# An attention kernel for recommendation, written anew: history turned on VectorE and regrouped by DMA, in steps of 20 batch rows

### What does this kernel compute?

```python
D = 256; A = 64; S = 50; B = 512; H = 4; HD = D // H
qe = jnp.broadcast_to(query[:, None, :], history.shape)
act_in = jnp.concatenate([qe, history, qe - history, qe * history], axis=-1)
h = prelu(act_in @ W1.T + b1, a1)            # 1024 -> 64
h = prelu(h @ W2.T + b2, a2)                 # 64 -> 64
scores = (h @ W3.T + b3)[..., 0]             # 64 -> 1
scores = jnp.where(mask, scores, neg_inf)
interest = jnp.einsum('bs,bsd->bd', softmax(scores), history)
q = (query @ Wq.T + bq).reshape(B, H, 1, HD)
k = (history @ Wk.T + bk).reshape(B, S, H, HD).transpose(0, 2, 1, 3)
v = (history @ Wv.T + bv).reshape(B, S, H, HD).transpose(0, 2, 1, 3)
logits = jnp.where(mask, jnp.einsum('bhqd,bhkd->bhqk', q, k) / sqrt(HD), neg_inf)
mha = jnp.einsum('bhqk,bhkd->bhqd', softmax(logits), v).reshape(B, D) @ out_w.T + out_b
z = jnp.concatenate([interest, mha], axis=-1) @ Wo.T + bo
z = layernorm(z) * ln_w + ln_b
return prelu(z, ao)
```

### Which lines change?

The kernel is written anew; the reference and the host's layout of the inputs stay. A step has 20 batch rows (four groups of five, 1,000 history rows), and there are 25 such steps and one of 12 rows, all written out without hardware loops.

- History is loaded with two adjacent history rows per partition (25 pairs of a batch row on 25 partitions). VectorE turns it in 32 x 32 blocks into `flip`; 16 DMAs per step, each of 32 partitions x 2 KB, regroup the blocks from `flip` into `hT`, which has three buffers. TensorE and ScalarE take no part in it.
- The query is spread on ScalarE (`qn`, eight copies a step) to the layout of `hT` before VectorE multiplies the two.
- The second layer has one matmul for each half of `h1` with a weight that stands twice side by side (64 x 128), so each sum is made twice; ScalarE evicts both as one relu with the scale +1 on one side and -1 on the other, and the third layer's weight carries the slope. VectorE's second PReLU falls away.
- Masks are added by two bf16 matmuls into the bank of the logits, to which the scores are accumulated too; one masked minimum, one exponential and one reciprocal serve both branches. The normalisation is applied to the pooled sums.
- The output is finished in five blocks of up to 120 rows, on VectorE but for a power on GpSimd.

```diff
+    G = 4
+    J = 2
+    SJ = S // J
+    E = 5
+    T = 32
+    K = P // T
+    NF = B // (G * E)
+    NS = NF + 1
+    RING = 6
+    SLOTS = C * J * G * T
...
+        hist = sb("hist", [P, RING, G, J, D])
+        flip = sb("flip", [P, 2, K, SLOTS])
+        hT = sb("hT", [P, 3, K, C, J, G, T])
+        qhT = sb("qhT", [P, 2, K, C, J, G, T])
+        qn = sb("qn", [P, 2, C, K, G, T])
...
         @block.sync
+            def load(n):
...
+                at_least(sp, pool_done, n - RING + 1)
...
+            def shuffle(n):
+                sp.wait_ge(flipped, J * (n + 1))
+                at_least(sp, layer2, n - 2)
+                for j in range(K):
+                    for i in range(K):
+                        sp.dma_start(hT[j * T:(j + 1) * T, n % 3, i, :, :, :, :].rearrange("p c j g t -> p (c j g t)"),
+                                     flip[i * T:(i + 1) * T, n % 2, j, :]).then_inc(shuffled[n % 3], 16)
...
+            for n in range(3, NS):
+                shuffle(n)
+                if n + RING - 3 < NS:
+                    load(n + RING - 3)
...
         @block.tensor
-            def turn(q, k, r, it, groups=(0, 1)):
...
+            def first_layer(n):
+                wait_shuffled(pe, n)
+                at_least(pe, h1_sum, n - 1)
+                into = bank[FIRST + n % 2]
+                for i in range(2 * C):
+                    c = i % C
+                    if i >= C:
+                        pe.wait_ge(qhT_ready, C * n + c + 1)
+                    x, slot = (hT, n % 3) if i < C else (qhT, n % 2)
+                    for j in range(J):
+                        ins = mm(into[j * A:(j + 1) * A, :], w1T[:, i, :],
+                                 view(x, slot * K * SLOTS + c * J * G * T + j * G * T, [(T, G), (SLOTS, K), (1, T)]),
+                                 i == 0, i == 2 * C - 1)
+                ins.then_inc(layer1, 1)
+
+            def second_layer(n):
+                w = per_set(n) * SJ
+                pe.wait_ge(h1_ready, n + 1)
+                at_least(pe, h2_ready, n)
+                for j in range(J):
+                    side = slice(j * A, (j + 1) * A)
+                    ins = mm(bank_view(SECOND + j, 0, [(P, G), (1, w)]), w2T[side, :, :].rearrange("p r a -> p (r a)"),
+                             view(h1, 0, [(P, G), (1, w)], A, j * A))
+                ins.then_inc(layer2, 1)
+
+            def logits_of(n):
+                into, e = LOGITS + n % 2, per_set(n)
+                at_least(pe, masked, n - 1)
                 for c in range(C):
+                    for g in range(G):
+                        mm(bank[into][32 * g:32 * g + 32, 0:J * P], kq[:, c, n * G + g, :],
+                           view(hT, (n % 3) * K * SLOTS + c * J * G * T + g * T, [(G * T, J), (SLOTS, K), (1, T)]),
+                           c == 0, False)
...
+                    mm(valid, to_row[:, :], view(mask_b, n * S, [(SJ, J), (0, E), (1, SJ)], GB), False, False)
+                    mm(valid, not_row[:, :], same_b[:, :], False, False)
...
+            def scores_of(n):
...
+                for g in range(G):
+                    ins = mm(bank_view(LOGITS + n % 2, 0, [(P, J), (1, w)], 32, 32 * g),
+                             (w3_x if n < NF else w3_last)[:, :],
+                             view(h2, g * P, [(G * P, J), (1, w)]), False, True)
+                ins.then_inc(scores, 1)
...
+            def pool_rows(n):
+                rows_ = per_set(n) * SJ
+                pe.wait_ge(p_placed, n + 1)
+                for j in range(J):
+                    for g in range(G):
+                        ins = mm(bank[SOFT][32 * g:32 * g + 32, D:2 * D], p_w[0:rows_, j, g, :],
+                                 hist[0:rows_, n % RING, g, j, :], j == 0, j == J - 1)
+                ins.then_inc(pool_done, 1)
...
+            def step(n):
...
+                if here(0):
+                    first_layer(n)
...
+                if here(1):
+                    scores_of(n - 1)
...
+                if here(2):
+                    pool_rows(n - 2)
...
+                if here(0):
+                    logits_of(n)
...
+                if here(0):
+                    second_layer(n)
...
+                if here(2):
+                    turn_pooled(n - 2)
                 if here(1):
+                    turn_p(n - 1)
...
         @block.scalar
+            def spread_query(n):
+                e_n = per_set(n)
+                at_least(act, qhT_ready, C * (n - 1))
+                pieces = [(e, i, max(e * SJ, i * T), min((e + 1) * SJ, (i + 1) * T))
+                          for e in range(e_n) for i in range(K) if max(e * SJ, i * T) < min((e + 1) * SJ, (i + 1) * T)]
+                for e, i, r0, r1 in pieces:
+                    ins = act.copy(view(qn, ((n % 2) * C * K + i) * G * T + r0 - i * T,
+                                        [(K * G * T, C), (T, G), (1, r1 - r0)]),
+                                   view(qT, n * GB + e, [(B, C), (e_n, G), (0, r1 - r0)]))
+                ins.then_inc(qn_ready, 1)
+
+            def activate2(n):
...
+                act.activation(view(h2, 0, [(P, G * J), (1, w)]), bank_view(SECOND, 0, [(512, J), (P, G), (1, w)]),
+                               ACT.Relu, bias=b2_s[:, :], scale=side_of[:, 0:1]).then_inc(h2_ready, 1)
...
         @block.vector
+            def flip_blocks(n):
+                dve.wait_ge(ld_hist[n % RING], 16 * (n // RING + 1))
+                if n >= 2:
+                    wait_shuffled(dve, n - 2)
+                for j in range(J):
+                    dve.transpose(view(flip, (n % 2) * K * SLOTS + j * G * T, [(J * G * T, C), (SLOTS, K), (1, G * T)]),
+                                  view(hist, (n % RING) * G * J * D + j * D, [(T, C * K), (J * D, G), (1, T)])
+                                  ).then_inc(flipped, 1)
+
+            def times_query(n, c):
+                at_least(dve, layer1, n - 1)
+                dve.wait_ge(qn_ready, n + 1)
+                wait_shuffled(dve, n)
+                dims = [(SLOTS, K), (G * T, J), (1, G * T)]
+                dve.tensor_tensor(view(qhT, (n % 2) * K * SLOTS + c * J * G * T, dims),
+                                  view(hT, (n % 3) * K * SLOTS + c * J * G * T, dims),
+                                  view(qn, ((n % 2) * C + c) * K * G * T, [(G * T, K), (0, J), (1, G * T)]),
+                                  ALU.mult).then_inc(qhT_ready, 1)
...
+            def step(n):
...
+                if here(-2):
+                    flip_blocks(n + 2)
+                if here(-1) and n > 0:
+                    times_query(n + 1, 0)
                 if here(0):
+                    add_query(n)
+                    prelu1(n)
...
                 if here(1):
+                    mask_rows(n - 1)
...
+                if here(-1):
+                    times_query(n + 1, 1)
                 if here(1):
+                    invert_sums(n - 1)
```

More of the change, by code:

```diff
@@ L38, in at_least @@
 def at_least(engine, semaphore, count):
-    if isinstance(count, int) and count <= 0:
+    if count <= 0:
         return
@@ L114, in rec_kernel @@
+        rows_b = sb("rows_b", [P, 3, D])
+        bo_b, lnw_b, lnb_b = (rows_b[:, i, :] for i in range(3))
         w1_n = sb("w1_n", [P, 4, C, A])
@@ new lines, in rec_kernel @@
+        mix_done, mix_kept, b_mix_done, b_mix_ready = (
+            sem("mix_done"), sem("mix_kept"), sem("b_mix_done"), sem("b_mix_ready"))
+        flipped, qn_ready, qhT_ready = sem("flipped"), sem("qn_ready"), sem("qhT_ready")
+        shuffled = [sem(f"shuffled{k}") for k in range(3)]
+        layer1, h1_sum, h1_ready = sem("layer1"), sem("h1_sum"), sem("h1_ready")
+        layer2, h2_ready = sem("layer2"), sem("h2_ready")
+        scores, masked, exped, recips = sem("scores"), sem("masked"), sem("exped"), sem("recips")
@@ L239, in _ @@
+            for r in range(2):
+                load_weight(query_n[:, 2 * r:2 * r + 2, :], query[r * B // 2:(r + 1) * B // 2, :], ld_query[r])
+            load(0)
+            load_weight(wqT[:, :, :], wq_t, ld_wq)
+            load_weight(wk_n[:, :, :], wk, ld_wk)
+            load(1)
+            shuffle(0)
+            load(2)
+            shuffle(1)
+            load(3)
+            shuffle(2)
+            load_weight(outw_n[:, :, :], out_w, ld_late)
             load_weight(woT[:, :, :], wo_t, ld_late)
-            for r in range(2):
-                load(1, 1, r)
@@ L254, in _ @@
[L254 to L262, removed]
-            sp.wait_ge(stored, 16 * (BB - 1))
+            for n in range(4, RING):
+                load(n)
+            for n in range(3, NS):
+                shuffle(n)
+                if n + RING - 3 < NS:
+                    load(n + RING - 3)
@@ L369, in _ @@
-            inverse_deviation(BB)
+            pool.memset(minus_half[:, :], -0.5).then_inc(half_made, 1)
+            pool.wait_ge(half_made, 1)
+            for t in range(NB + 1):
+                side = slice(0, (BLOCKS[t][1] - BLOCKS[t][0]) * GB if t < NB else R_LAST)
```

(224 more changed lines are left out.)

1041 lines of the change are left out of this document (399 added, 642 removed).

### Where does the old version spend its time?

How to read it: one execution, slowest core, us unless ns; L and a number is a source line. 1 busy time by engine, 2 the same in 40 slices (tenths; PEclk the granted TensorE clock), 3 DMA queues, 4 the chain that set the end, 5 groups by cost and what they waited for, 6 DMA issues and landing times.

```text
span 306.4 us, 6146 instructions
## 1 busy us (share of the span) xinstructions
PE 289.9 (95%) x2360; PEld 155.7 (51%) x2360; DVE 192.0 (63%) x411; ACT 111.8 (36%) x200; POOL 71.4 (23%) x103
## 2 busy tenths in 40 slices
PE   5669999999999999999999999999999999999993
PEld 4334355454545565554646464655555555635462
DVE  4735248667676765576858566776767655775523
ACT  3222844252525252523434333425252524323310
POOL 6100044020202030255302030285030300670000
PEclk9958999999999999999999999999999999999999
DMA  7977266034343334161626161443525250000000
GB/s 178 206 210 195 54 192 202 3 101 116 96 121 107 109 95 124 43 164 28 156 56 175 39 180 34 107 107 81 150 59 155 61 153 0 0 17 0 2 2 17
DMA packets 30446, 29.84 MB, mean 97 GB/s; under 512 B 2464, under 2 KB 30240, under 8 KB 30432
## 3 DMA queue, kind: packets, MB, share of 16 engines
q1 hardware_dynamic: 28976, 28.45, 35.3%
q0 software_dynamic: 272, 0.89, 0.9%
q10 hardware_dynamic: 1184, 0.30, 0.5%
HBM read 29.11 MB, written 0.52 MB: 97 GB/s over the span
## 4 chain that ended last, share of the span: by engine, by line
PE 77%; issue 9%; DMA 6%; POOL 3%; DVE 2%; ACT 1%; SPq 0%; POOLq 0%; DVEq 0%
PE psum L374 57%; PE psum L473 14%; DMA hist<-in_history_dram 6%; PE psum L561 3%; PE psum L535 2%; PE psum L542 2%; ACT kq L684 1%; POOL y L344 1%; DVE qhT L855 1%; DMA out_dram<-y 1%; POOL zn L335 0%; POOL zn L347 0%; SPq L231 0%; POOL zn L340 0%; POOL zn L338 0%
## 5 line engine op out<-in xcount | busy, mean ns | idle before, releaser
L855 DVE TENSOR_TENSOR qhT<-hT,qT 128x800 f32<-128x800 f32 x64 | 72.2, 1166 | 14.3 <-ACT hT L693 14.3
L693 ACT COPY hT<-psum 128x800 f32<-128x800 f32 x64 | 51.2, 828 | 74.6 <-PE psum L473 74.6
L473 PE MATMUL psum<-ident,hist 100*128 100x100 f32 x512 | 54.0, 255 | 5.3 <-DMA hist<-in_history_dram 5.3
L473 PEld LDWEIGHTS psum<-ident,hist 100*128 100x128 f32 x512 | 48.1, 143 | 13.5 <-DMA hist<-in_history_dram 6.9
L374 PE MATMUL psum<-hT,w1T 128*64 128x400 f32 x256 | 50.8, 519 | 0.7 <-DVE small L889 0.7
L374 PE MATMUL psum<-qhT,w1T 128*64 128x400 f32 x256 | 48.4, 499 | 0.0
L698 ACT ACTIVATE h<-psum,b_s 128x400 f32<-128x400 f32 x32 | 19.0, 594 | 78.9 <-PE psum L374 78.9
L302 POOL COPY kq_quad<-kq 128x256 f32 (+1 forms) x16 | 6.4, 398 | 136.2 <-PE psum L374 102.2
L861 DVE TENSOR_TENSOR h<-psum,u 128x400 f32<-128x400 f32 x32 | 18.4, 575 | 23.9 <-PE psum L374 23.0
L873 DVE SCALAR_TENSOR_TENSOR h<-h,columns_c 128x400 f32<-128x400 f32 x32 | 20.3, 635 | 17.5 <-ACT h L698 17.5
L374 PE MATMUL psum<-hist,p_w 100*32 100x256 f32 x512 | 30.9, 382 | 0.3 <-DVE p_w L913 0.3
(11 more groups left out here) (130 smaller groups left out, 271.1 us busy)
## 6 DMA issues: line engine op xcount, KB each, us to landing
hist<-in_history_dram SPq DMA_DIRECT2D x32, 800.0 KB
hist<-in_query_dram SPq DMA_DIRECT2D x1, 512.0 KB, 4.5
woT<-in_wo_t_dram SPq DMA_DIRECT2D x1, 512.0 KB, 11.7
rows_b<-in_rows_dram POOLq DMA_DIRECT2D x1, 384.0 KB, 8.6
out_dram<-y POOLq DMA_DIRECT2D x3, 128.0 KB, 2.1
w_n<-in_w_t_dram ACTq DMA_DIRECT2D x1, 256.0 KB, 7.1
wqT<-in_wq_t_dram SPq DMA_DIRECT2D x1, 256.0 KB, 6.4
hist<-in_wk_dram SPq DMA_DIRECT2D x1, 256.0 KB, 16.5
```

What stands on the lines that cost most here:

```text
L473: ins = pe.transpose(bank[2 * ab + c][:, t * TR:(t + 1) * TR], hist[0:TR, k, (2 * r + ab) * NK + t, c * P:(c + 1) * P], ident[0:TR, 0:TR])
L693: act.copy(view(hT, (((k % 2) * 2 + r) * C) * 2 * GR + ab * GR, [(2 * GR, C), (1, GR)]), psum[:, 2 * ab:2 * ab + 2, 0:GR]).then_inc(hT_rea ...
L855: dve.tensor_tensor(view(qhT, off, dims), view(hT, (k % 2) * 2 * C * 2 * GR + off, dims), qT[:, :, bass.ds(g * GB, GB)].unsqueeze(3).to_br ...
```

### How long did it take before?

| | before |
|---|---|
| time, median of 3 | 307.88 us |
| profiled execution, span | 306.4 us |
| TensorE busy | 289.9 us (95%) |
| VectorE busy | 192.0 us (63%) |
| ScalarE busy | 111.8 us (36%) |
| GpSimd busy | 71.4 us (23%) |
| turns of history on TensorE, L473 | 54.0 us |
| first layer on TensorE, two groups | 50.8 + 48.4 us |
| query product on VectorE, L855 | 72.2 us |
| DMA queue of SyncE | 28.45 MB, 35.3% of 16 engines |

### What was predicted before the run?

The prediction took the regrouping copies on SyncE, in a loop of waits over two steps, as the new limit: first layer at about 22 us, 26 steps of 9.5 are 247, the end 15, so 284 us, range 262 to 314.

### Faster or slower?

Slower: a run takes 15.1% more time than it did.

The kernel got slower: 353.82 us, the median of 4 runs (352.96 to 355.99), beside 308.03 us for the kernel before (4 runs), a ratio of 1.151 (95% interval 1.147 to 1.156). The prediction was 284 us with a range of 262 to 314, and 0.17 for slower.

A forecast was written before the change was run, and what follows sets the result against it.

The forecast's parts named there:

- TensorE's own step: TensorE's matmuls, transposes and mask matmuls for a step of 20 rows: 7.7 to 8.6 us, 0.39 to 0.43 per row.
- The second layer's two 64-row halves: Second-layer matmuls on TensorE: 500 to 1,000 columns a step, as the halves may or may not run together.
- VectorE was forecast at 7.2 us a step: Two block turns, two query products of 1,024 elements, sums and PReLU take VectorE about 7.2 us per step; no bound.
- the term D: History load and regrouping copies on SyncE, from pooling to query product: about 9 us at 0.4 to 0.45 per issue.
- the prediction's strongest counter-case: Each copy issue on SyncE costs 0.59 us: D 12 us, a step about 11, kernel 318 us; chance of slower 0.17.
- the prediction's own sum: First layer starts at about 22 us, 26 steps of 9.5 are 247, the pipeline's end 15: 284 us.
- the loop of waits: Two-step loop: 5 us to pooling, D for load and copies, 5 us from product to turns; a step of 9.5 us.
- The order of load and copies: Each step's copies on SyncE are issued behind a history load that waits for pooling two steps back.

### Why was the prediction wrong?

**The main cause.** The change takes the turn of the history off TensorE but puts 16 small SBUF-to-SBUF copies per step on SyncE, and issuing them one after the other is what the kernel now waits for. An issue takes 0.59 us and 0.04 us follow, so 16 take 10.1 us in a step in which TensorE needs 7.8. The cleanest proof leaves the copies as they are: with 8 of the 16 issued by GpSimd instead, the kernel took 315.5 us instead of 353.8, 38 us of a loss of 46 on the kernel before, which took 308. With a quarter of the bytes in each copy on SyncE it took 346.9 us (one run), so bytes are not the main cause. With the same bytes in 4 copies of 128 partitions (the move between partition blocks left out) it took 294.4 us, 59 less for fewer issues together with a better shape.

**Steps that held.** The prediction had TensorE's own step at 7.7 to 8.6 us for 20 rows, from 1.78 ns per float32 column of side-by-side tiles. With 4 wide copies and the later loads issued by ScalarE, a step without waits took 7.83 us, 0.39 us per row against 15.46 / 32 = 0.48 before. (A step that finishes a block of output rows took 10.85 us there; the sum had no term for it.) The second layer's two 64-row halves do run side by side: 1.11 us for both in the changed kernel at the full clock, where 500 columns at 1.78 ns are 0.89 and twice that 1.78. The Trainium skill, "TensorEngine Tiling (Array Packing)", section "Available Configurations", lists two tiles of 64 rows by 128 columns; the trace agrees by that 1.11 us. VectorE was forecast at 7.2 us a step and was busy 190.8 / 26 = 7.3; it is no bound.

**The step that failed.** It is the term D, the time from the issue of a load that waited for pooling, through the 16 copies behind it, to the query product. The prediction put D at 9 us, from 0.40 to 0.45 us per issue and 2 us to land; measured are 12.7 us (load issued at 145.22, product begun at 157.93), and 0.59 us per issue. The price was set near the 0.43 us median of the big history loads, and 0.59 was left to the prediction's strongest counter-case. Yet the only 16 issues of the same kind, SBUF to SBUF, had taken 581 / 594 / 987 ns (shortest, median, longest) in the kernel before. The new copies have 507 / 591 / 1608 ns: the row of the same kind was right, and the median of another kind was not. The bytes of a copy do not set the price: it is 0.59 us at 64 KB and at 16 KB, 0.60 us for 256 KB on 128 partitions. With the measured step of 12.0 us in place of 9.5, the prediction's own sum gives 22 + 26 x 12.0 + 15 = 349 us, against 353.8 measured.

**The counter-case was right in kind and too low as well.** It had each issue at 0.59 us, a step of about 11 us and 318 us, with a chance of 0.17; the range of 262 to 314 left it out. Its own terms add up to 22 + 26 x 11 + 15 = 323. It had two steps, once round the loop of waits, at 22 us (5 to the pooling, D = 12, and 5 from the product to the turns); measured are 24.1 us, 12.7 for D and 11.4 for the other two together. After its waits TensorE works at half clock: in the chain the second layer took 2.04 us after such a wait, 1.11 us elsewhere, and the turns 1.05 instead of 0.59. The granted clock over the first 2.6 us was 0.50, that is 1.2 GHz instead of 2.4. These 1.4 us are about what the two took beyond the forecast 10.

```profile
155.00:160.00 5.00, 0.47 (x6) 0.11 (x2) 2.03 (x3) 0.00 (x0) 0.00 (x0) 0.79 0.70 169
160.00:162.60 2.60, 2.02 (x5) 0.56 (x5) 2.60 (x6) 0.60 (x2) 0.00 (x0) 0.50 1.09 302
162.60:166.00 3.40, 3.40 (x16) 1.66 (x16) 1.73 (x2) 3.30 (x12) 0.00 (x0) 0.68 0.65 142
166.00:170.00 4.00, 4.00 (x50) 1.52 (x46) 1.49 (x2) 0.47 (x1) 0.00 (x0) 1.00 0.23 55
```

These are stretches of the changed kernel: bounds, length, busy time of TensorE, its weight loads, VectorE, ScalarE and GpSimd, granted clock, DMA share, GB/s. TensorE is busy 0.47 us of the first 5, then runs at 0.50 of its clock, and is back at 1.00 by the last stretch. Over the whole run the clock was 0.89, before 0.98. The same 1,956 matmul instructions kept TensorE busy 268.3 us here and 249.2 us with 4 copies of 128 partitions and the loads on ScalarE, so an estimate of what the clock cost it is 19 us; how much of that lies on the chain of waits was not measured.

**The order of load and copies was seen, and is the second cause.** The prediction said that the copies are issued behind a load that waits for pooling. Moving the later loads to ScalarE alone gave 330.8 us, 23 us less; SyncE then issued copies back to back and was still the bound. With 4 wide copies the same move gave 268.4 instead of 294.4 us. With the 16 copies shared by SyncE and GpSimd it gave only 8 us, 307.8 instead of 315.5; why less is open.

**What was missing: the shape of a copy.** The prediction gave the copies' transfer 2 us to land and nothing for their 32 partitions. Issued 8 by SyncE and 8 by GpSimd, with the loads on ScalarE and all of the work done, the kernel took 307.8 us, level with before. With 4 issues, the loads on ScalarE and the same bytes, copies of 128 partitions gave 268.4 us and copies of 32 partitions (with rows of 8 KB instead of 2) 294.4 us. The queue that carries them took 153 us of the 16 engines' time in the latter instead of 100, and 144 us with all 16 real copies, of 32 partitions and 2 KB rows, on SyncE. The Trainium skill, "SBUF — State Buffer", section "Door 1: The DMA port swizzle", says that a transfer on partitions 0 to 31 reaches 8 of 16 SBUF ports, and gives 189 GB/s there against 328 for 128 partitions. The direction agrees; the time in the engines rose here by 1.4 to 1.5, and which ports were busy no run shows.

**Where the expected gain is.** The best time seen in this arrangement is 268.4 us, 13% under the kernel before, but only with copies that do not regroup across partition blocks, so it is not a kernel that computes the reference. With the real regrouping the best run was 307.8 us. Of the 39 us between them, 26 go with the shape of the copies as tested in fours; the other 13 are open.

### What carries over to other kernels?

Count the issues of a DMA queue per step and multiply by the row of the same kind in the trace (here 16 x 0.63 = 10.1 us against 7.8 us of matmuls) before counting bytes. A queue that is 61% busy in its engines can be busy nearly nine tenths of the time at its issuer (21.2 of 24.1 us here). Do not put a load that waits for a late stage in front of copies that an early stage needs in one queue: that order was worth 23 to 26 us with all copies on SyncE, and 8 with half of them elsewhere. Where data must move between blocks of partitions, price the shape of the copy as well, 144 to 153 against 100 us of engine time for the same bytes here. And where a counter-case rests on the row of the same kind, keep it inside the range.

### What did the runs show of the hardware?

- An issue on SyncE costs about the same for 16, 64 or 256 KB of SBUF-to-SBUF copy (0.59 to 0.60 us), and with 0.37 us or more for a 1 MB load its price does not follow the bytes. GpSimd took 0.50 us for an issue of the same 64 KB copy.
- With the loads issued by ScalarE, the queue of the copies moved 35.7 MB in 100 us of 16 engines' time where they had 128 partitions and 2 KB rows, in 144 us with 32 partitions and 2 KB rows, and in 153 us with 32 partitions and 8 KB rows.
- VectorE turns 128 x 1,024 float32 in 32 x 32 blocks in 1.22 us, the same as a product of that size took here.
- After TensorE had idled for 5.1 us its granted clock was 0.50 of full in the 2.6 us that came next, and the second layer took 2.04 us instead of 1.11.
